# Convolution stage: kernels of up to eight images mixed as block products and kept in DRAM, two convolutions in one slot

## Chip, cores, metric

One core of a Trainium2 chip runs the whole program in one launch. The metric is the device time of that launch in microseconds; the time before is the median of three runs. Engines are named as the profile names them: PE is TensorE, DVE is VectorE, ACT is ScalarE, POOL is GpSimd, SP issues the transfers.

## What is computed

Four stages run one after the other on 32 images of 64 channels and 32 x 32 pixels: a convolution block, a mixture of experts, an involution, a second mixture of experts. Only the first is touched by the change. Cut to what matters:

```python
def _L0_conv_ref(x, router_w, router_b, w1, w2, g1, b1, m1, v1, g2, b2, m2, v2):   # x is (32, 64, 32, 32)
    def _cond_conv(x, w_bank, r):
        k = jnp.einsum('be,eoihw->boihw', r, w_bank)      # one 3x3 kernel per image, from 8 experts
        def one(xb, kb):
            return jax.lax.conv_general_dilated(xb[None], kb, window_strides=(1, 1), padding=[(1, 1), (1, 1)], ...)[0]
        return jax.vmap(one)(x, k)
    r = jax.nn.sigmoid(jnp.mean(x, axis=(2, 3)) @ router_w.T + router_b)
    out = jax.nn.relu(_bn(_cond_conv(x, w1, r), g1, b1, m1, v1))
    out = _bn(_cond_conv(out, w2, r), g2, b2, m2, v2)
    return jax.nn.relu(out + x)
...
x = x + _L0_conv_ref(_ln_c(x), ...)        # _ln_c: normalized over the channels of each pixel
```

So each image is normalized, its channel means give eight shares between 0 and 1, the shares mix two banks of eight kernels (64 x 64 x 3 x 3) into the image's two kernels, and the image runs through two convolutions.

## The kernel before

`conv_stage` is one block with a program for each engine; semaphores order them. An image lies as 128 partitions (64 channels, twice: upper and lower half of the rows) by 512 columns. Each image n passes through these steps, named by their functions:

- SP loads the image into `x_cm` (two tiles); PE transposes it (`turn_rows`), ACT copies it out (`copy_rows`), DVE sums (`row_sums`), POOL subtracts the mean (`norm`), ACT squares, DVE sums the squares (`row_squares`), POOL takes the power -0.5 and scales (`norm`); PE transposes back into `cm_bank` (`turn_normed`).
- ACT copies `cm_bank` with its sum (`copy_n`) and writes its float16 part into a bordered tile, DVE the rest (`split_n`): an operand is a high and a low float16 part. The sum goes through DVE (`route`), PE (`router`), DVE (`route_logits`) and ACT (`sigmoid`) and becomes eight shares in `mix_pair`.
- Mixing, per image: DVE sums four expert terms for the first kernel (`mix1`) and two for the second (`mix2`), POOL builds `mixers` from the shares, and PE adds up halves of the experts with these as weights (L1210, L1212, L1220, float32, 288 columns). ACT and DVE split the result into high and low float16 (`w1_high`, `w1_low`, `w2_high`, `w2_low`).
- `conv1`: 9 taps x high and low x two halves, 36 matmuls of 512 columns into `c1_bank`, two halves side by side on 64 columns of the array each. ACT (`relu1`) and DVE (`split_act`) write `bordered2`. `conv2` is the same into `c2_bank`; then `scale2` on DVE, `relu2` on ACT, `add_residual` on POOL, `turn_out` on PE, `copy_out` on ACT, `store` on SP.

The order on each engine is written out by hand in `sample`: on PE, for image i, `conv1(i)`, `turn_rows(i + 3)`, `turn_out(i - 1)`, `mix2(i + 1)`, `conv2(i)` with `turn_normed(i + 2)` after its third tap and `mix1(i + 1)` after its sixth, then `router(i + 2)`. `over_samples` writes out the first two and last four images and loops over the others in pairs. Every engine takes its instructions strictly in this order, so what is queued behind a wait waits too.

Of the kernel before, what the change touches and what calls it, by code (L numbers as in the profile page):

```python
# [773 lines left out]
def conv_stage(nc, x, out_rows, weights, samples, semaphores):  # L774

# [4 lines left out]
    cols = taps * 64  # L786

    with ExitStack() as ctx:
# [6 lines left out]
        def sem(label):  # L795
# [4 lines left out]
        twin = sb("twin", [128, 128])  # L800
        bank1 = sb("bank1", [128, experts // 2, cols])
        bank2 = sb("bank2", [128, experts // 2, cols])
        bn_in = sb("bn_in", [128, 8])
        bn_var, bn_scale, bn_shift = sb("bn_var", [128, 2]), sb("bn_scale", [128, 2]), sb("bn_shift", [128, 2])
        router_w, router_b = sb("router_w", [128, experts]), sb("router_b", [128, experts])
        mean_ones = sb("mean_ones", [128, 128])
        consts = sb("consts", [128, 4, 8])
        x_cm = [sb(f"x_cm{q}", [128, 512]) for q in range(2)]
# [3 lines left out]
        centred, squared, normed = (sb(f"norm{n}", [128, 512]) for n in range(3))  # L812
        n_half = [sb(f"n_half{q}", [128, 512]) for q in range(2)]
        n_new, n_sum = sb("n_new", [128, 512]), sb("n_sum", [128, 1])
        bordered1 = [sb(f"bordered1{q}", [128, width, width], F16) for q in range(2)]
        bordered2 = sb("bordered2", [128, width, width], F16)
        router_z, logits = sb("router_z", [128, experts]), sb("logits", [128, experts])
        mix_pair = sb("mix_pair", [128, experts // 2])
        mixers = sb("mixers", [128, 2, 128])
        part1, part2 = sb("part1", [128, cols]), sb("part2", [128, cols])  # L820
        w1_hi, w1_lo, w2_hi, w2_lo = ([sb(f"w{n}{q}", [128, cols], F16) for q in range(2)] for n in range(4))
# [5 lines left out]
        loaded, filled, bordered = sem("loaded"), sem("filled"), sem("bordered")  # L827
        bn_step, bn_ready = sem("bn_step"), sem("bn_ready")
        x_in = [sem(f"x_in{q}") for q in range(2)]
        half_in = [sem(f"half_in{q}") for q in range(2)]  # L830
        out_done = [sem(f"out_done{q}") for q in range(2)]
        rows_turned, rows_ready, sums, variances = sem("rows_turned"), sem("rows_ready"), sem("sums"), sem("variances")
        norm_step, centred_ready, squared_ready = sem("norm_step"), sem("centred_ready"), sem("squared_ready")
        normed_ready, cm_turned, n_ready, n_hi_ready = sem("normed_ready"), sem("cm_turned"), sem("n_ready"), sem("n_hi_ready")
        n_kept = sem("n_kept")
        bordered1_ready = sem("bordered1_ready")
        z_ready, router_mm, logits_ready = sem("z_ready"), sem("router_mm"), sem("logits_ready")
        pair_ready, mixers_ready, part2_step = sem("pair_ready"), sem("mixers_ready"), sem("part2_step")
        part1_step, mixed1, w1_hi_ready, w1_ready = sem("part1_step"), sem("mixed1"), sem("w1_hi_ready"), sem("w1_ready")
        mixed2, w2_hi_ready, w2_ready = sem("mixed2"), sem("w2_hi_ready"), sem("w2_ready")  # L840
# [4 lines left out]
        loads = [(identity[:, :], weights["identity"]), (twin[:, :], weights["twin"]), (bank1[:, :, :], weights["bank1"]),  # L845
                 (bank2[:, :, :], weights["bank2"]), (bn_in[:, :], weights["bn"]), (router_w[:, :], weights["router_w"]),
                 (router_b[:, :], weights["router_b"])]
# [3 lines left out]
        def _(sp):  # L851
# [4 lines left out]
            def load_x(n, q):  # L856
                at_least(sp, rows_turned, n - 1)
                load_halves(x_cm[q], n, x_in[q])

            def load_half(n, q):  # L860
                at_least(sp, summed_ready, n - 1)
                load_halves(x_half[q], n, half_in[q])

            def store(i, q):
                sp.wait_ge(out_ready, i + 1)
                sp.dma_start(out_rows[i], out[q][:, :]).then_inc(out_done[q], 16)

            def sample(i, q, half, first, left):
                if left > 3:
                    load_x(i + 4, q)  # L870
                if left:
                    load_half(i + 1, 1 - q)
                if not first:
                    store(i - 1, 1 - q)

            load_x(0, 0)
            load_x(1, 1)
            for dst, src in loads:
                sp.dma_start(dst, src).then_inc(loaded, 16)
            load_half(0, 0)  # L880
            load_x(2, 0)
            load_x(3, 1)
            over_samples(sp, samples, sample)
            store(samples - 1, (samples - 1) % 2)
# [4 lines left out]
        def _(pool):  # L889
# [3 lines left out]
            nc.gpsimd.memset(mean_ones[:, :], 1.0 / 1024).then_inc(filled, 1)  # L893
            for tile in (*bordered1, bordered2):
                nc.gpsimd.memset(tile[:, :, :], 0.0).then_inc(bordered, 1)
            pool.wait_ge(filled, 5)
            pool.wait_ge(loaded, 16 * len(loads))

            kinds = bn_in[:, :].rearrange("p (n k) -> p k n", k=4)
            nc.gpsimd.tensor_scalar(bn_var[:, :], kinds[:, 3, :], 1.0, eps_bn, ALU.mult, ALU.add).then_inc(bn_step, 1)  # L900
            pool.wait_ge(bn_step, 1)
# [26 lines left out]
            def add_residual(i, q, half):  # L928
                pool.wait_ge(relued_ready, i + 1)
                pool.wait_ge(half_in[q], half * 32 + 32)  # L930
                at_least(pool, out_turned, i)
                nc.gpsimd.tensor_tensor(summed[:, :], relued[:, :], x_half[q][:, :], ALU.add).then_inc(summed_ready, 1)

            def make_mixers(n):

                pool.wait_ge(pair_ready, n * 2 + 2)
                at_least(pool, mixed2, n)
# [834 lines left out]
```

## Time and profile before

| | us |
|---|---|
| median of 3 runs (3845.68 to 3847.73) | 3846.58 |
| profiled execution, its own time | 3847.28 |
| its span, first to last instruction | 3845.5 |
| convolution stage, start to the next stage's first transfer | 529.56 |
| PE busy in the whole span | 3551.6 (92%) |
| DVE, ACT, POOL busy in the whole span | 2576.4, 1838.7, 1691.5 |

The sum of the prediction is made against the profiled execution; its own time is 1.8 us above its span, and 0.70 us above the median. The convolution stage is the first seventh of the span. Times in the rows are microseconds from the start of the span. A timeline row gives start, duration, engine, line, operation, out<-in, shapes and count; in brackets the idle time before it and what ended it. A matmul in float32 shows as two records.

### The profile page before, as it was taken

What the parts mean: (1) busy time and instruction counts of PE and PEld (TensorE: products, weight loads), DVE (VectorE), ACT (ScalarE), POOL (GpSimd) and SP (SyncE); (2) the same over time, 40 slices, a digit from 0 to 9 for tenths busy, and PEclk for the clock granted to TensorE, in tenths of its full rate; (3) what the DMA queues carried; (4) which work ended last, traced back from release to release, by engine and by line L of the source; (5) the groups of instructions that cost most, each with busy time, mean ns of one, the idle gap of its engine ahead of it and who ended that gap; (6) DMA issues with size and microseconds to landing.
All of it is one profiled execution on the core that took longest, in us unless ns stands there. A gap on an engine that the chain in (4) does not pass through costs nothing. (4 is left out here: it accounts for less than half of the span.)

```text
span 3845.5 us, 81269 instructions
## 1 busy us (share of the span) xinstructions
PE 3551.6 (92%) x27552; PEld 1462.4 (38%) x27552; DVE 2576.4 (67%) x4657; ACT 1838.7 (48%) x3213; POOL 1691.5 (44%) x1762
## 2 busy tenths in 40 slices
PE   5999969999999999999996899999699999999998
PEld 3555533333333333333332344444333333333333
DVE  5888858888888888888885566665344444444443
ACT  3555534444444444444443223232466666666665
POOL 4555524444444444444444233331454445445543
PEclk9999989999999999999998999999899999999999
DMA  1111134444444444444443677775333333333332
GB/s 65 50 56 50 51 103 106 106 106 106 106 106 106 106 106 106 106 106 106 106 103 80 110 119 116 117 118 91 90 92 85 72 86 91 88 73 82 91 92 53
DMA packets 244203, 356.38 MB, mean 93 GB/s; under 512 B 131248, under 2 KB 138288, under 8 KB 243376
## 3 DMA queue, kind: packets, MB, share of 16 engines
q1 hardware_dynamic: 239408, 345.65, 40.5%
q10 hardware_dynamic: 4608, 8.39, 0.8%
q8 instruction: 99, 1.62, 0.2%
q14 instruction: 88, 0.72, 0.1%
HBM read 308.09 MB, written 45.83 MB: 92 GB/s over the span
## 5 line engine op out<-in xcount | busy, mean ns | idle before, releaser
L338 POOL TENSOR_TENSOR F_total<-F_total,F_weighted 128x512 f32<-128x512 f32 x640 | 814.1, 1272 | 1310.1 <-DVE F_weighted L554 789.8
L687 PE MATMUL F_h_bank<-F_xs,F_w_hi 128*128 128x512 f16 x3072 | 1171.2, 381 | 27.5 <-DVE F_hidden L533 23.7
L688 PE MATMUL F_h_bank<-F_xs,F_w_lo 128*128 128x512 f16 x3072 | 1166.0, 380 | 0.0
L698 PE MATMUL F_o_bank<-F_hidden,F_w_out 128*64 128x512 f32 x4096 | 1005.7, 606 | 19.9 <-DVE F_hidden L533 17.2
L399 ACT ACTIVATE F_silu<-F_h_bank 128x512 f32<-128x512 f32 x1024 | 608.6, 597 | 799.6 <-PE F_h_bank L688 796.2
L533 DVE TENSOR_TENSOR F_hidden<-F_silu,F_h_bank 128x512 f32<-128x512 f32 x1024 | 685.6, 685 | 169.5 <-ACT F_silu L399 162.9
L395 ACT ACTIVATE F_hidden<-F_h_bank,F_b 128x512 f32<-128x512 f32 x1024 | 646.4, 686 | 317.1 <-PE F_h_bank L688 313.5
L687 PEld LDWEIGHTS F_h_bank<-F_xs,F_w_hi 128*128 128x128 f16 x3072 | 300.4, 98 | 662.8 <-issue 258.8
L1537 DVE TENSOR_TENSOR C_products<-C_y_bank,C_t 128x512 f32<-128x512 f32 x512 | 318.0, 684 | 223.3 <-PE C_y_bank L1599 223.3
L698 PEld LDWEIGHTS F_o_bank<-F_hidden,F_w_out 128*64 128x64 f32 x4096 | 242.7, 136 | 548.9 <-issue 415.8
L688 PEld LDWEIGHTS F_h_bank<-F_xs,F_w_lo 128*128 128x128 f16 x3072 | 301.0, 98 | 262.1 <-issue 2.2
L551 DVE SCALAR_TENSOR_TENSOR F_weighted<-F_o_bank,F_b,F_gate_bc 128x512 f32<-128x512 f32 x192 | 143.9, 749 | 339.7 <-PE F_o_bank L698 339.3
L554 DVE TENSOR_TENSOR F_weighted<-F_o_bank,F_gate_bc 128x512 f32<-128x512 f32 x448 | 305.5, 688 | 28.2 <-PE F_o_bank L698 11.8
L1229 PE MATMUL A_c_bank<-A_bordered,A_w 128*64 128x512 f16 x2304 | 280.1, 388 | 2.6 <-DVE A_bordered L1128 2.2
L1599 PE MATMUL C_y_bank<-C_windows,C_band_hi 32*64 32x512 f16 x4096 | 252.6, 382 | 24.1 <-DVE C_products L1537 11.9
L1599 PE MATMUL C_y_bank<-C_windows,C_band_lo 32*64 32x512 f16 x4096 | 236.0, 378 | 0.0
L1485 ACT ACTIVATE C_out<-C_j_bank 32x512 f32<-32x512 f32 x128 | 75.5, 590 | 218.9 <-PE C_j_bank L1623 216.6
L1229 PEld LDWEIGHTS A_c_bank<-A_bordered,A_w 128*64 128x64 f16 x2304 | 123.0, 110 | 130.3 <-issue 32.8
L1599 PEld LDWEIGHTS C_y_bank<-C_windows,C_band_hi 32*64 32x64 f16 x4096 | 102.6, 104 | 109.2 <-DVE C_products L1537 55.0
L1623 PE MATMUL C_j_bank<-C_products,C_sum_j 128*32 128x512 f32 x1024 | 136.4, 605 | 0.6 <-DVE C_products L1537 0.6
L458 DVE TENSOR_TENSOR F_xs<-F_x_bank,F_xs 64x512 f16<-64x512 f32 x128 | 88.2, 689 | 66.7 <-ACT F_xs L370 64.7
L454 DVE TENSOR_REDUCE F_row<-F_norm 128x8 f32<-128x512 f32 x64 | 43.6, 682 | 112.7 <-ACT F_norm L365 112.7
(173 smaller groups left out, 3810.5 us busy)
## 6 DMA issues: line engine op xcount, KB each, us to landing
F_gate_bc<-gate_rows SPq DMA_DIRECT2D x768, 256.0 KB, 6.5
C_windows<-padded SPq DMA_DIRECT2D x256, 152.0 KB, 5.6
A_x_cm<-in_x SPq DMA_DIRECT2D x64, 128.0 KB, 2.7
A_x_half<-in_x SPq DMA_DIRECT2D x64, 128.0 KB, 2.6
rows<-A_out SPq DMA_DIRECT2D x32, 256.0 KB, 2.0
F_x_ln<-rows SPq DMA_DIRECT2D x32, 256.0 KB, 11.5
F_x<-rows SPq DMA_DIRECT2D x32, 256.0 KB, 5.3
rows<-F_y SPq DMA_DIRECT2D x32, 256.0 KB, 5.6
```

The source lines that it names most:

```text
L338: nc.gpsimd.tensor_tensor(total[:, c, :], total[:, c, :], weighted[:, k % 2, :], ALU.add).then_inc(added, 1)
L395: nc.scalar.activation(hidden[:, u % ring, :], h_bank[:, u % 4, :], ACT.Gelu, bias=b1[:, w:w + 1]).then_inc(hidden_ready, 1)
L399: nc.scalar.activation(silu[:, u % 4, :], h_bank[:, u % 2, :], ACT.Silu).then_inc(silu_ready, 1)
L533: nc.vector.tensor_tensor(hidden[:, u % ring, :], silu[:, u % 4, :], h2_bank[:, u % 3, :], ALU.mult).then_inc(hidden_ready, 1)
L551: ins = nc.vector.scalar_tensor_tensor(dst, o_bank[:, g % 2, :], b2[:, k:k + 1], gate_bc[q][:, k, c * 512:c * 512 + 512], ALU.add, ALU.mult)
L554: ins = nc.vector.tensor_tensor(dst, o_bank[:, g % 2, :], gate_bc[q][:, k, c * 512:c * 512 + 512], ALU.mult)
L687: nc.tensor.matmul(dst, w_hi[m][:, w:w + 128], cols, start=True, stop=False)
L688: nc.tensor.matmul(dst, w_lo[m][:, w:w + 128], cols, start=False, stop=True).then_inc(h2_ready if m else h1_ready, 1)
L698: last = nc.tensor.matmul(o_bank[64 * e:64 * e + 64, g % 2, :], w_out[:, column(u), :], hidden[:, u % ring, :], start=n < 2, stop=n >= upp ...
L1229: last = nc.tensor.matmul(bank[64 * h:64 * h + 64, :], weight[:, tap * 64:tap * 64 + 64], image[:, 16 * h + dy:16 * h + dy + 16, dx:dx + 3 ...
L1537: nc.vector.tensor_tensor(products[:, (4 * k + r) % 8, :].rearrange("p (k c) -> p k c", c=16), y_bank[:, r, :].rearrange("p (k c) -> p k c ...
L1599: last = nc.tensor.matmul(y_bank[64 * s:64 * s + 64, r, :], weight[rows, (4 * g + d) * 64:(4 * g + d) * 64 + 64], group_of(q, rows, s, d, ...
```

## The change

- **Mixing in groups.** The images form six groups (2, 2, 4, 8, 8 and 8). The bank lies as 128 partitions (two convolutions x 8 groups of input channels x 8 experts) by 4608 columns (8 input channels x 9 taps x 64 output channels), in 9 pieces of 512. One small matmul per image (`router`) gives its shares on all partitions; `spread_shares` puts the shares of a group into a block pattern of 128 x 16 per image (`own_part`); nine matmuls (`mix`, up to 128 x 128 by 512 columns, float32) give the kernels of the whole group, in two halves of `mix_bank`. ACT and DVE split each piece (`kernels_high`, `kernels_low`), SP stores it to a DRAM tensor `kernels`, and loads each image's two kernels from there into a ring of three (`load_w`).
- **Order.** In slot t PE runs `conv1(t)` and then `conv2(t - 1)`, each in thirds, with the transposes, the router and the mixing between them; the output of image t - 2 is finished in the same slot. The norm of an image runs two steps ahead of its transpose back, and images are normalized up to twelve ahead (`ring`): six before the first slot, two per slot in slots 0 to 5, one after that. Groups are mixed before the first slot and in slots 0, 2, 6, 14 and 22. There is no loop; all slots are written out.
- **Loads.** Image 0 and the identity come first, then small tiles, then the bank in three parts. `x_cm` is a ring of four, `normed`, `bordered2` and `n_sum` are rings of two, `n_half` and `bordered1` of twelve. POOL clears six bordered tiles (three before), DVE eight.
- **Gone.** `twin`, `mixers`, `part1`, `part2`, `mean_ones`, `keep_n` and `n_new`, `route`, `route_logits`, `make_mixers`.

The diff, cut to its core:

```diff
+    pieces = 9
+    ring = 12
+    group_start = (0, 2, 4, 8, 16, 24, samples)
+    first_steps = 6
+    mixed_in_slot = {0: 1, 2: 2, 6: 3, 14: 4, 22: 5}
+    def steps_of(t):
+        return (2 * t + 6, 2 * t + 7) if t < 6 else (t + 12,)
...
         @block.sync
+            def load_w(i):
+                at_least(sp, c2_done, i - 2)
+                sp.wait_ge(kernels_out, 160 * (group_of(i) + 1))
+                for part, tiles in enumerate((w_hi, w_lo)):
+                    source = kernels[part, i].rearrange("(k o) (c x) -> (o c) k x", k=2, c=8)
+                    for copy in range(2):
+                        sp.dma_start(tiles[i % 3][64 * copy:64 * copy + 64, :, :], source).then_inc(w_in[i % 3], 16)
+            def store_kernels(g, those):
...
+                for at in those:
+                    upto = min(pieces, at + 2)
+                    span = slice(at * 512, upto * 512)
+                    sp.wait_ge(k_hi_ready, g * pieces + upto)
+                    sp.dma_start(kernels[0, first:last].rearrange("n c x -> (n c) x")[:, span], k_hi[0:used, span]
+                                 ).then_inc(kernels_out, 16)
...
+            for n in range(first_steps):
+                load_x(n + 4)
+                if n == 3:
+                    store_kernels(0, (0, 2))
+            store_kernels(0, (4, 6, 8))
+            load_w(0)
+            for t in range(samples + 2):
+                g = mixed_in_slot.get(t)
+                if t + 1 < samples:
+                    load_w(t + 1)
+                load_x(steps_of(t)[0] + 4)
+                if g:
+                    store_kernels(g, (0, 2, 4))
+                if 1 < t + 1 < samples + 1:
+                    load_half(t)
+                if t > 1:
+                    store(t - 2)
+                if g:
+                    store_kernels(g, (6, 8))
+                if t < 6:
+                    load_x(steps_of(t)[1] + 4)
...
         @block.scalar
+            def kernels_high(g, those):
+                for j in those:
+                    act.wait_ge(mixed, g * pieces + j + 1)
+                    at_least(act, kernels_out, 160 * g)
+                    nc.scalar.activation(k_hi[0:used, j * 512:j * 512 + 512], mix_bank[0:used, j % 2, :], ACT.Copy
+                                         ).then_inc(k_hi_ready, 1)
...
+            act.wait_ge(bn_ready, 1)
+            for t in range(samples + 2):
+                if t > 1:
+                    relu2(t - 2)
+                kernels_high(g, (0, 1))
+                copy_rows(n[0])
+                kernels_high(g, (2,))
+                copy_n(n[0] - 2)
+                square(n[0])
+                if t < samples:
+                    relu1(t)
+                kernels_high(g, (3, 4))
+                sigmoid(n[0] - 2)
+                kernels_high(g, (5,))
+                if t < 6:
+                    copy_rows(n[1])
+                if t > 1:
+                    copy_out(t - 2)
+                kernels_high(g, (6, 7))
+                if t < 6:
+                    copy_n(n[1] - 2)
+                    square(n[1])
+                kernels_high(g, (8,))
...
         @block.vector
+            def spread_shares(g):
+                dve.wait_ge(share_ready, group_start[g + 1])
...
+            for t in range(samples + 2):
+                if g:
+                    spread_shares(g)
+                if t > 1:
+                    scale2(t - 2)
+                kernels_low(g, (0, 1))
+                row_sums(n[0])
+                kernels_low(g, (2,))
+                split_n(n[0] - 2)
+                row_squares(n[0])
+                if t < samples:
+                    split_act(t)
+                kernels_low(g, (3, 4, 5))
...
         @block.tensor
+            def mix(g, those):
+                for j in those:
+                    pe.wait_ge(spread_ready, g + 1)
+                    at_least(pe, k_lo_ready, g * pieces + j - 1)
+                    nc.tensor.matmul(mix_bank[0:used, j % 2, :], spread[:, 0:used // 16, :].rearrange("p n c -> p (n c)"),
+                                     bank[:, j * 512:j * 512 + 512], start=True, stop=True).then_inc(mixed, 1)
...
-            def sample(i, q, half, first, left):
-                conv1(i, q)
-                if left > 2:
-                    turn_rows(i + 3, 1 - q, half + (1 + q))
-                if not first:
-                    turn_out(i - 1)
-                if left:
-                    mix2(i + 1)
-                conv2(i, q, left)
...
+            for n in range(first_steps):
+                if n == 2:
+                    pe.wait_ge(loaded, 16 * len(loads))
+                turn_rows(n)
+                turn_normed(n - 2)
+                router(n - 2)
+                if n == 3:
+                    pe.wait_ge(bank_in, 48)
+                    mix(0, range(5))
+                if n == 4:
+                    mix(0, range(5, pieces))
+            for t in range(samples + 2):
+                g = mixed_in_slot.get(t)
+                n = steps_of(t)
+                conv1(t, thirds[0])
+                mix(g, (0, 1))
+                turn_rows(n[0])
+                conv1(t, thirds[1])
+                mix(g, (2,))
+                turn_normed(n[0] - 2)
+                conv1(t, thirds[2])
+                mix(g, (3, 4))
+                conv2(t - 1, thirds[0])
+                router(n[0] - 2)
+                mix(g, (5,))
+                if t < 6:
+                    turn_rows(n[1])
+                if t > 1:
+                    turn_out(t - 2)
+                conv2(t - 1, thirds[1])
+                mix(g, (6, 7))
+                if t < 6:
+                    turn_normed(n[1] - 2)
+                conv2(t - 1, thirds[2])
+                mix(g, (8,))
+                if t < 6:
+                    router(n[1] - 2)
```

## Rows read from the trace of the kernel before

**Rows 1.** Stretches: length; busy (count) of PE, PEld, DVE, ACT, POOL; clock, DMA, GB/s

```profile
40.00:60.00 20.00, 12.10 (x61) 7.07 (x62) 7.54 (x15) 7.11 (x14) 10.24 (x13) 0.66 0.15 47
...
240.00:280.00 40.00, 39.80 (x287) 22.18 (x284) 34.05 (x46) 21.54 (x43) 22.28 (x23) 1.00 0.15 46
...
516.00:519.00 3.00, 1.50 (x14) 0.82 (x16) 1.39 (x2) 1.20 (x2) 0.00 (x0) 1.00 0.22 87
```

**Rows 2.** Timeline of PE, one image of the steady stretch

```profile
304.72 4.16 PE L1229 MATMUL A_c_bank<-A_bordered,A_w 128*64 128x512 f16 x36
308.82 0.66 PE L1184 MATMUL A_psum<-A_identity,A_x_cm 128*128 128x128 f32 x4
309.31 0.64 PE L1256 MATMUL A_psum<-A_identity,A_summed 128*128 128x128 f32 x4
310.02 1.21 PE L1210 MATMUL A_mix_bank<-A_bank,A_mixers 128*128 128x288 f32 x4
...
313.10 1.51 PE L1229 MATMUL A_c_bank<-A_bordered,A_w 128*64 128x512 f16 x12
314.54 0.66 PE L1193 MATMUL A_psum<-A_identity,A_norm 128*128 128x128 f32 x4
315.12 1.51 PE L1229 MATMUL A_c_bank<-A_bordered,A_w 128*64 128x512 f16 x12
316.57 1.24 PE L1220 MATMUL A_mix_bank<-A_part,A_twin 128*128 128x288 f32 x4
317.74 1.51 PE L1229 MATMUL A_c_bank<-A_bordered,A_w 128*64 128x512 f16 x12
...
319.51 4.16 PE L1229 MATMUL A_c_bank<-A_bordered,A_w 128*64 128x512 f16 x36
```

**Rows 3.** Timeline, end of the stage: last convolution, next stage's first transfer

```profile
517.50 4.16 PE L1229 MATMUL A_c_bank<-A_bordered,A_w 128*64 128x512 f16 x36 [2.24 <-DVE A_bordered L1128]
...
529.56 0.34 SPq L218 DMA_DIRECT2D F_x_ln<-rows  x1
```

**Rows 4.** Timeline of ACT and DVE around copy_n, split_n, relu1 and split_act

```profile
300.43 0.60 ACT L972 ACTIVATE A_n_new<-A_psum 128x512 f32<-128x512 f32 x1 [1.38 <-PE A_psum L1193]
...
301.70 1.42 DVE L1075 TENSOR_TENSOR A_bordered<-A_psum,A_bordered 64x512 f16<-64x512 f32 x2
...
308.93 0.75 ACT L1008 ACTIVATE A_c_bank<-A_c_bank,A_bn_shift,A_bn_scale 128x512 f32<-128x512 f32 x1 [2.04 <-PE A_c_bank L1229]
...
310.34 1.42 DVE L1128 TENSOR_TENSOR A_bordered<-A_c_bank,A_bordered 64x512 f16<-64x512 f32 x2 [0.24 <-ACT A_bordered L1013]
```

**Rows 5.** Timeline of POOL, first and last step of the norm of image 0

```profile
16.83 0.20 POOL L912 TENSOR_TENSOR A_row<-A_row,A_consts 128x8 f32<-128x8 f32 x1 [0.70 <-DVE A_row L1065]
...
21.91 1.04 POOL L925 TENSOR_TENSOR A_norm<-A_norm,A_row 128x512 f32<-128x512 f32 x1
```

**Rows 6.** Groups by line, 0 to 900: busy, mean ns of one, idle before

```profile
L932 POOL TENSOR_TENSOR A_summed<-A_relued,A_x_half 128x512 f32<-128x512 f32 x32 | 47.0, 1470 | 32.4 <-ACT A_relued L1019 32.4
...
L895 POOL MEMSET A_bordered<- 128x1156 f16 x3 | 3.1, 1064 | 0.0
```

**Rows 7.** Timeline of PE: first transposes and first convolution

```profile
14.18 1.12 PE L1184 MATMUL A_psum<-A_identity,A_x_cm 128*128 128x128 f32 x4 [14.18 <-DMA A_router_b<-in_l_conv_router_b]
...
50.49 6.51 PE L1229 MATMUL A_c_bank<-A_bordered,A_w 128*64 128x512 f16 x36
```

**Rows 8.** DMA issues of the page: count, KB each, us to landing

```profile
C_windows<-padded SPq DMA_DIRECT2D x256, 152.0 KB, 5.6
A_x_cm<-in_x SPq DMA_DIRECT2D x64, 128.0 KB, 2.7
...
rows<-A_out SPq DMA_DIRECT2D x32, 256.0 KB, 2.0
```

**Rows 9.** Instructions of tile A_x_half: ns to issue, min/median/max

```profile
L854 SPq DMA_DIRECT2D A_x_half<-in_x x64: 466/468/602, 7.3 to 500.3; - x64
```

**Rows 10.** Tile F_gate_bc, 540 to 1500: its transfers

```profile
DMA to landing us min/median/max: 3.4/7.5/12.8
```

More of the change, by code:

```diff
@@ L878, in _ @@
+            load_halves(x_cm[0], 0, x_in[0])
+            sp.dma_start(identity[:, :], weights["identity"]).then_inc(identity_in, 16)
+            for n in range(1, 4):
+                load_x(n)
             for dst, src in loads:
                 sp.dma_start(dst, src).then_inc(loaded, 16)
[L880 to L884, printed above, removed]
+            for n in range(3):
+                span = slice(n * 3 * 512, (n + 1) * 3 * 512)
+                sp.dma_start(bank[:, span], weights["bank"][:, span]).then_inc(bank_in, 16)
@@ L942, in sample @@
-            def sample(i, q, half, first, left):
-                if left > 2:
-                    norm(i + 3)
-                add_residual(i, q, half)
-                if left > 1:
-                    make_mixers(i + 2)
-            for n in range(2):
-                norm(n)
-                make_mixers(n)
-            norm(2)
-            over_samples(pool, samples, sample)
+                nc.gpsimd.tensor_tensor(summed[:, :], relued[:, :], x_half[i % 2][:, :], ALU.add).then_inc(summed_ready, 1)
@@ L1019, in relu2, with copy_out @@
                 nc.scalar.activation(relued[:, :], scaled[:, :], ACT.Relu, bias=bn_shift[:, 1:2]).then_inc(relued_ready, 1)
-            def copy_out(i, q, half):
+            def copy_out(i):
                 act.wait_ge(out_turned, i + 1)
-                at_least(act, out_done[q], half * 16)
-                nc.scalar.activation(out[q][:, :], out_bank[:, :], ACT.Copy).then_inc(out_ready, 1)
-            def sample(i, q, half, first, left):
-                relu1(i)
-                if left > 2:
-                    copy_rows(i + 3)
-                if not first:
-                    copy_out(i - 1, 1 - q, half - 1 + q)
-                if left:
-                    w2_high(i + 1, 1 - q)
-                if left > 1:
-                    copy_n(i + 2, q)
-                if left > 2:
-                    square(i + 3)
-                if left:
-                    w1_high(i + 1, 1 - q)
-                relu2(i)
-                if left > 1:
-                    keep_n(i + 2, q)
-                    sigmoid(i + 2)
@@ L1045, in _ @@
-            for n in range(2):
+                at_least(act, out_done[i % 2], i // 2 * 16)
+                nc.scalar.activation(out[i % 2][:, :], out_bank[:, :], ACT.Copy).then_inc(out_ready, 1)
+            act.wait_ge(loaded, 16 * len(loads))
+            for n in range(first_steps):
                 copy_rows(n)
+                copy_n(n - 2)
                 square(n)
-                copy_n(n, n)
-                keep_n(n, n)
-                sigmoid(n)
-                if n == 0:
-                    w2_high(0, 0)
-                    w1_high(0, 0)
@@ new lines, in kernels_low @@
+            def kernels_low(g, those):
+                if g is None:
+                    return
+                used = 16 * (group_start[g + 1] - group_start[g])
+                for j in those:
+                    span = slice(j * 512, j * 512 + 512)
+                    dve.wait_ge(k_hi_ready, g * pieces + j + 1)
+                    nc.vector.tensor_tensor(k_lo[0:used, span], mix_bank[0:used, j % 2, :], k_hi[0:used, span], ALU.subtract
+                                            ).then_inc(k_lo_ready, 1)
@@ L1215, in mix1 @@
[L1215 to L1222 removed]
+                if not 0 <= n < samples:
+                    return
+                pe.wait_ge(n_ready, n + 1)
@@ L1662, in next_stage @@
         semaphores.clear()
-    conv_stage(nc, x, rows[0], stages["l0_conv"], samples, semaphores)
+    conv_stage(nc, x, rows[0], kernels, stages["l0_conv"], samples, semaphores)
     next_stage()
```

423 lines of the change are left out of this document (182 added, 241 removed).

## The prediction

> **What bounds the kernel now.** I read the busy time by stretches first. In the convolution stage TensorE is busy for 39.80 of 40 us at the full granted clock, the other engines are far below that, and DMA runs at 0.15 of its share [rows 1]. So this stage is bound by TensorE's queue, and a change is worth what it takes out of that queue, less what it lets stand idle. Next I read the queue of one image on the timeline [rows 2]. From one start of the first convolution to the next pass 14.79 us: 4.10 first convolution (304.72 to 308.82), 0.49 turn_rows, 0.71 turn_out, 3.08 mix2, 1.44 for a third of the second convolution, 0.58 turn_normed, 1.45 next third, 1.17 mix1, 1.77 last third and router (0.33 of it). No gap is left. The stage's last convolution ends at 521.66 (517.50 + 4.16) and the next stage's first transfer is issued at 529.56 [rows 3].
>
> **The plain slot.** From t = 6 on, a slot handles one image in each step. Of the 14.79 us, mix2 and mix1 go (3.08 + 1.17 = 4.25). The first convolution is now cut in thirds; three thirds of 1.44 instead of 4.10 add 0.22. Router, transposes and second convolution remain. TensorE's queue is then 14.79 - 4.25 + 0.22 = 10.76 us. What DVE, ACT and POOL lose with the old mixing (the bank products, two of the splits, keep_n, make_mixers) is off the path and gives nothing by itself; nor do the larger rings and the loop written out, since no gap stands in rows 2 for them to close.
>
> Do the others keep up? Times within a slot: the second convolution of the slot before ends at 0; scale2, relu2 and the residual add (1.47 on POOL [rows 6]) are over by 3.1, and turn_out wants them at 7.3. turn_rows ends at 2.0, turn_normed at 4.05, the first convolution at 5.5. copy_n starts at 4.15, and split_n ends 2.69 later (300.43 to 303.12 [rows 4]) at 6.8. ACT then squares and reaches relu1 at 6.65; from there to the end of split_act pass 2.83 (308.93 to 311.76 [rows 4]): 9.5. The next first convolution needs this c1_bank at 10.76: **1.3 us of slack**. POOL's norm takes 6.12 from mean to normalized tile (16.83 to 22.95 [rows 5]), and with ACT's copy_n in its middle about 7.4: from 3.6 to 11.0. The next add comes at 12.5. So TensorE still binds. I take 10.76 and bound it by 10.4 (transposes at 0.49 as in turn_rows) and 11.2 (a third of the slack lost with every wait).
>
> **The blocks.** A block product has two passes (float32) of 512 columns. mix2 has 12 passes of 288 columns in 3.08, mix1 4 in 1.17; the difference gives 0.239 per pass and 0.21 for the break. At 512 columns a pass is 0.425. Nine blocks: 18 x 0.425 = 7.65, and six breaks x 0.21, together 8.9 us per group, where eight images paid 8 x 4.25 = 34 until now [rows 2]. The mix wait (two halves of mix_bank, freed by ACT's k_hi and DVE's k_lo) stands in front of turn_out and the second convolution: the sixth block needs k_lo of the fourth, which on DVE is behind split_act, at about 13.3 where TensorE arrives at 12.2. That is a 1.2 us wait per plain mixing slot: 10.76 + 8.9 + 1.2 = 20.9.
>
> **Before the first convolution** (50.49 now). Now everything waits until 14.18 for the last small load, queued behind both banks [rows 7]. The change loads image 0 and identity first, and ACT waits for four small tiles, behind 13 issues on SP of up to 0.60 and a landing of 2.0 to 2.7 [rows 8, 9]: 10.4. Image 0 then takes the 7.6 it takes now from the end of its transposes (15.30 [rows 7]) to its normalized tile (22.95 [rows 5]), and POOL norms the others at 6.3 each with the hand-over: 18.0, 24.4, 31.3 (a batch norm step in between), 37.4. Shares of images 0 and 1 are there at 33.6; five blocks follow, the first two at half clock (1.7 each): to 43. copy_rows, row_sums of image 4 are queued behind their k_hi and k_lo on ACT and DVE, so POOL stands idle from 37.4 to 44 and ends image 4 at 50.0, image 5 at 57.6. The other four blocks end at 50.8. SP has waited at load_x(9) for turn_rows(5) until 49.9; eight issues of 0.47 to 0.60 later it is 53.8, the stores land at 55.8 (2.0 [rows 8]), load_w(0) issues four in 2.0 and lands 2.7 later: the first convolution starts at **60.4**. bn_ready, moved behind the sixth norm, comes at 58.5, and ACT and DVE, which wait there for it, are in time. Bounds: 55 (all blocks at full clock, nothing behind the x loads) and 69 (small loads at 14.2 as today, load_w landing in 5.6 like the windows). The DVE memsets are hidden ahead of 10.4: eight times 1.06, POOL's price [rows 6], ends at 9.3; from half of that to a quarter more it costs 0 to 1.
>
> **Slots 0 to 6.** A double slot adds turn_rows, turn_normed and a router (0.58 + 0.58 + 0.33): 12.25. Slot 0 has no second convolution and no turn_out (7.24), slot 1 no turn_out (11.54), four have 12.25, slot 6 has 10.76, three mix (26.7): 105.2 of TensorE work. Waits, walked through queue by queue: 2.4 because slot 0 starts at half clock (the same convolution now takes 6.51 [rows 7] for 4.16 [rows 3]); sixth block 2.7, 1.2 and 1.1; spread_shares waits for the last sigmoid of its group, with scale2 queued behind it on DVE and TensorE waiting for it, 1.5 and 1.0; router in slots 4 and 5 waits 0.7 and 1.3 for copy_n, because POOL needs two norms and an add (about 15) where TensorE needs 12.3, and the slack of two images is used up there. Together 11.9, so **117.1**; I bound the waits by 0 and 24.
>
> **The sum.** 60.4 + 117.1 = 177.5. Slots 7 to 13: 7 x 10.76 = 75.3. Slot 14: 20.9. Slots 15 to 19: 53.8. Slots 20, 21 without turn_rows: 20.4. Slot 22 without norm work, mixing: 18.5. Slots 23 to 31, 9 x 9.1 = 81.9 (no norm work, fewer breaks). Slot 32: second convolution 4.3 and 2.3 of waiting for the add. Sum 277.4: the last convolution ends at 454.9, not 521.66. The tail is the same chain. That is 66.8 us less: 3847.28 - 66.8 = 3780.5; the median lies 0.7 below the profiled execution: **3780**.
>
> **Weights by way of DRAM.** SP's load_w(t+1) waits for the second convolution two images back, at the start of slot t; behind it stand load_x, kernel stores, load_half and store, all wanted a slot or more later. Four transfers of 144 KB are issued in 2.0 and land 2.7 (x_cm) to 5.6 (windows, 152 KB) later [rows 8]: at 5 to 8 of 10.76, covered. For the first image of a group the stores come first: last k_lo 1.5 into the slot, landed at 4, load_w landed at 9; the slack is 1.7.
>
> The Trainium skill speaks against that path: Perfetto Trace Analysis, section DMA Optimizations, says that transfers under 2 KB carry a large overhead each, and these rows have 1,152 bytes. By it the landing would lie at or above the windows' end of my bounds; the sum only moves where it passes the slot, which is the rival below.
>
> **The clock.** The granted clock was partly 0.50 in 40 to 60 [rows 1], after TensorE had done little but transposes; it stayed 1.00 in 516 to 519, with TensorE busy for 1.50 of 3 us and a wait of 2.24 in it [rows 1, 3]. My longest wait inside the slots is 2.7, so I leave the clock high there; rival (e) is the other case.
>
> The Trainium skill, TensorE: Matmul & The Clock Gate, section Why this matters for your kernels, warns that idle gaps between bursts of matmuls send the array back to half clock; that is (e), and the 1.00 of rows 1 beside the wait of rows 3 speaks against it.
>
> **Rivals.** (a) *The chain through ACT and DVE binds the plain slots*, not TensorE: the slack of 1.3 is gone and slots take 12.3. Against: split_act ends at 9.5. For: it rests on ACT's order square, relu1, and one late hand-over moves all of it. Some 20 slots x 1.5 = 30: 3810. Chance 0.15. (b) *The waits in slots 0 to 6 don't arise and the start is at 55*: 11.9 + 5.4 less: 3763. Chance 0.12. (c) *The blocks run one by one*, each waiting for k_hi and k_lo in the queues of ACT and DVE (two blocks per 2.5 us and whatever stands ahead), 9 more per mixing slot: 5 x 9 = 45: 3825. The mixing then gives little of what it promises. Chance 0.08. (d) *Slower: load_w comes late in every slot.* If it lands later than the slot, the slot is as long as the load. F_gate_bc, 256 KB a transfer out of DRAM, landed in 3.4 to 12.8 [rows 10]; with 12.8 load_w would be in at 14.9: 16 plain slots + 4.1, nine short + 5.8, four double + 2.5, together 128: 3909. It turns into a loss from about 12.8 into the slot on (66.8 / 32 = 2.1 over 10.76). Against: eight of those transfers, 2 MB, were in flight, here 0.6 MB. Chance 0.05. (e) *The clock falls in the four longest waits of slots 0 to 6*, and each time a convolution runs at half speed, 6.51 for 4.16: 4 x 2.35 = 9.4 more: 3790. Chance 0.05.
>
> **How the numbers follow.** My forecast has 0.55, with 3764 to 3800 of its own. All low bounds together: 3780 - 5 - 12 - 9 = 3754; all high: 3780 + 9 + 12 + 11 = 3812. I take 3758 to 3812, which holds the forecast, (a), (b) and (e). About 0.2% is what a measurement here can tell from no change; only (d) loses: slower 0.05, same 0.01, faster 0.94.
>
> **What would show it.** Starts of the first convolution 10.8 apart in slots 8 to 13 with TensorE busy over 0.98; 20 to 22 in slots 14 and 22; first start near 60; waits of TensorE for k_lo of 1 us in mixing slots; w_in never the releaser in plain slots. A first start beyond 70, plain slots beyond 11.5, or w_in as the releaser make it wrong.

## The result and the profile after

The changed kernel takes **3777.35 us** (four runs, 3772.76 to 3780.24) where the kernel before takes 3847.09: a ratio of 0.9818, with a 95% interval from 0.9801 to 0.9835. The prediction was 3780. The profiled execution of after has 3776.3 us of its own; the sum of the prediction, made against the profiled execution of before, was 3780.5.

I split the span at the first memset of each stage on POOL (start, duration, engine, line, what). In before the first border falls on the same instant as the transfer in [rows 3], 529.56. The kernel before:

```profile
2085.97 0.21 POOL L1405 MEMSET C_consts<- 128x8 f32 x4 [4.93 <-POOLq L1661]
2698.05 0.25 POOL L277 MEMSET F_consts<- 128x8 f32 x5 [46.49 <-POOLq L1661]
```

The changed kernel:

```profile
span 3774.5 us, 79100 instructions
...
451.69 0.25 POOL L277 MEMSET F_consts<- 128x8 f32 x5 [5.04 <-POOLq L1686]
...
2007.95 0.21 POOL L1429 MEMSET C_consts<- 128x8 f32 x4 [5.37 <-POOLq L1686]
...
2627.03 0.25 POOL L277 MEMSET F_consts<- 128x8 f32 x5 [52.02 <-POOLq L1686]
```

| stage | before | after | difference |
|---|---|---|---|
| convolution | 529.6 | 451.7 | -77.9 (predicted -66.8) |
| first feed-forward | 1556.4 | 1556.3 | -0.1 |
| involution | 612.1 | 619.1 | **+7.0** (its code is unchanged) |
| second feed-forward | 1147.5 | 1147.5 | 0 |

So the forecast came out close by luck, because two misses point in opposite directions: the stage gained 11.1 more than predicted, and 7.0 went to a stage that the diff does not touch.

**Plain slots.** The stretches of after that answer to the middle row of [rows 1] (length; busy and count of PE, PEld, DVE, ACT, POOL; clock, DMA, GB/s) and TensorE's timeline of one slot, to [rows 2]:

```profile
200.00:240.00 40.00, 40.00 (x336) 20.80 (x335) 18.92 (x27) 24.94 (x48) 21.60 (x27) 1.00 0.44 135
```

```profile
224.52 4.16 PE L1235 MATMUL A_c_bank<-A_bordered,A_w 128*64 128x512 f16 x36
228.61 0.66 PE L1196 MATMUL A_psum<-A_identity,A_x_cm 128*128 128x128 f32 x4
229.19 1.51 PE L1235 MATMUL A_c_bank<-A_bordered,A_w 128*64 128x512 f16 x12
230.64 0.65 PE L1207 MATMUL A_psum<-A_identity,A_normed 128*128 128x128 f32 x4
231.22 2.83 PE L1235 MATMUL A_c_bank<-A_bordered,A_w 128*64 128x512 f16 x24
233.99 0.38 PE L1216 MATMUL A_psum<-A_n_sum,A_router_w 128*128 128x1 f32 x2
234.23 0.71 PE L1265 MATMUL A_psum<-A_identity,A_summed 128*128 128x128 f32 x4
```

TensorE is busy for the whole 40 us, and a slot takes 10.35 (224.52 to 234.87), not 10.76. The six thirds stand in runs of 36, 12 and 24 matmuls: wherever a third of one convolution meets a third of the other nothing stands between.

The slots behind the last mixing, 22:

```profile
367.24 5.48 PE L1235 MATMUL A_c_bank<-A_bordered,A_w 128*64 128x512 f16 x48 [0.71 <-issue]
...
373.32 8.13 PE L1235 MATMUL A_c_bank<-A_bordered,A_w 128*64 128x512 f16 x72
...
382.06 2.17 PE L1235 MATMUL A_c_bank<-A_bordered,A_w 128*64 128x512 f16 x18
```

From 24 on a slot is 72 matmuls and a turn_out, 8.74 (373.32 to 382.06).

**Start, and one wait.** Rows of TensorE before and in slot 0, answering to [rows 7], then the sixth block of slot 14:

```profile
33.77 3.21 PE L1227 MATMUL A_mix_bank<-A_bank,A_spread 128*32 128x512 f32 x4 [3.76 <-DVE A_spread L1123]
...
59.18 2.77 PE L1235 MATMUL A_c_bank<-A_bordered,A_w 128*64 128x512 f16 x12 [8.79 <-DMA A_w<-kernels]
...
74.36 1.89 PE L1227 MATMUL A_mix_bank<-A_bank,A_spread 128*32 128x512 f32 x2 [2.46 <-DVE A_k_lo L1135]
76.18 1.12 PE L1196 MATMUL A_psum<-A_identity,A_x_cm 128*128 128x128 f32 x4
...
260.77 1.10 PE L1227 MATMUL A_mix_bank<-A_bank,A_spread 128*128 128x512 f32 x2 [1.00 <-DVE A_k_lo L1135]
```

The first convolution starts at 59.18. After the wait of 2.46 two passes take 1.89, in slot 14 after 1.00 they take 1.10, and the four transposes 1.12 instead of 0.66: TensorE is at its lower clock again (60 to 80 us have a granted clock of 0.82).

**The involution stage.** Waits of TensorE (what, in total, times, longest), and the queue that brings TensorE's instructions (packets, MB). Before:

```profile
PE C_y_bank L1599 <- issue: 0.5, 1, 0.5
...
q8 instruction: 99, 1.62, 0.2%
```

After, with the first and the last of the four waits on its timeline:

```profile
PE C_y_bank L1623 <- issue: 8.1, 4, 2.7
...
q8 instruction: 116, 1.90, 0.2%
...
2102.73 0.41 PE L1623 MATMUL C_y_bank<-C_windows,C_band_lo 32*64 32x512 f16 x6 [2.70 <-issue]
...
2595.95 0.41 PE L1623 MATMUL C_y_bank<-C_windows,C_band_lo 32*64 32x512 f16 x5 [2.66 <-issue]
```

The 7 us are these waits. "issue" means that the profile shows nothing that ended a wait. All four stand in the middle of an image's tap products, where the program has no wait for an engine or a transfer. Two stand where TensorE goes through its loop for the first time, two in the images written out behind the loop; the passes between have none.

### The profile page after: what moved, and what is told of

The parts are those of the page before. It is cut to its first block and busy times, and to the rows that moved or that the text cites. A ratio compares the mean times of both kernels' runs of the same rounds, so it can differ in the third digit from the quotient of the medians.

```text
span 3774.5 us, 79100 instructions
## 1 busy us (share of the span) xinstructions
PE 3469.9 (92%) x27148; PEld 1383.8 (37%) x27148; DVE 2370.3 (63%) x4405; ACT 1806.2 (48%) x3139; POOL 1622.5 (43%) x1732
## 3 DMA queue, kind: packets, MB, share of 16 engines
q10 hardware_dynamic: 4608, 8.39, 0.8%
```

## Experiments

**Where TensorE's code lies.** Counted in the built programs (a float32 product counts four, each other matmul or transpose two) TensorE has 25,429 instructions before and 29,684 after: 99.3 and 116.0 times 256, and q8 brought 99 and 116 packets, about 16 KB each (1.62 and 1.90 MB). So one packet is taken as a piece of 256 instructions. The involution code starts 0.58 into such a piece before, and 0.21 into one after. Two kernels swap these places.

```diff
+            for _ in range(48):      # 80 in the kernel before, with its own tiles
+                nc.tensor.matmul(c1_bank[0:64, 0:1], w_hi[0][:, 0, 0:64],
+                                 bordered2[0][:, 0, 0:1], start=True, stop=True)
```

> The changed kernel with 48 matmuls of one column more on TensorE, after the last turn_out of the convolution stage. They change nothing that is read; they stand in TensorE's queue while copy_out, the store and the barrier still pass (3.8 us), so by themselves they cost 0 to 1 us. They push TensorE's later code back by 96 instructions. Theory A (where TensorE's code lies): the untouched involution stage went from 612.1 to 619.1 us because its TensorE code starts elsewhere in the pieces of 16 KB in which queue q8 brings instructions (99 packets and 1.62 MB before, 116 and 1.90 MB after, that is one piece for about 256 instructions); with 96 more it stands within a piece as before the change. Then the four waits of C_y_bank on 'issue' (8.1 us) fall to about 0.5, the stage takes 612 again, and the kernel about 3770. Theory B (the data: the new tensor in DRAM, other addresses of later tiles): nothing moves, the stage keeps 619, the kernel 3777. The convolution stage is the same by both.

> The kernel before, with 80 such matmuls of one column after its last turn_out: 160 instructions more, which puts TensorE's involution code within its 16 KB piece where the changed kernel has it. No DRAM tensor is added and the convolution stage is as before. Theory A: the involution stage takes about 619 instead of 612, with 'issue' waits of C_y_bank of several us, the kernel about 3854. Theory B: 612 and 3847. A third case, that the first waits need the whole changed code and not only its place, would give something between.

Measured: the changed kernel, shifted, takes 3768.98 (3768.36 to 3770.03); the kernel before, shifted, 3852.63 beside 3846.40 (ratio 1.0016, with a 95% interval from 1.0007 to 1.0026). Waits and borders of the changed kernel, shifted:

```profile
PE C_y_bank L1625 <- issue: 0.4, 1, 0.4
...
2006.39 0.21 POOL L1431 MEMSET C_consts<- 128x8 f32 x4 [5.01 <-POOLq L1688]
...
2618.99 0.25 POOL L277 MEMSET F_consts<- 128x8 f32 x5 [46.83 <-POOLq L1688]
```

The kernel before, shifted:

```profile
PE C_y_bank L1601 <- issue: 6.2, 4, 2.9
...
2086.94 0.21 POOL L1407 MEMSET C_consts<- 128x8 f32 x4 [4.94 <-POOLq L1663]
...
2704.18 0.25 POOL L277 MEMSET F_consts<- 128x8 f32 x5 [51.89 <-POOLq L1663]
```

The stage takes 612.6 and 617.2: the changed kernel loses its waits, the kernel before, without the new tensor, gets them. The place is the cause, theory A; theory B falls. The changed kernel gained 8.4 between medians, more than the 6.5 of this stage: in the profiled execution its convolution stage is 1.9 shorter too, 1.4 of it a matter of the clock in slot 0 (see the part on the clock).

**The loop written out.**

```diff
-            over_samples(pe, samples, sample)
+            one_by_one(pe, samples, sample)
```

> The changed kernel with TensorE's loop of the involution stage written out image by image; the other engines keep their loops, the work and its order are the same, and TensorE's code of that stage starts where it starts in the changed kernel. Theory A1 (the waits on 'issue' belong to the loop: its first pass, the jump back and the way out of it): they go, the stage takes 612, the kernel 3770. Theory A2 (a piece of instructions comes late wherever its border falls badly): they stay, or repeat along the stage, which takes 619 or more.

```profile
q8 instruction: 186, 3.05, 0.4%
...
PE C_y_bank L1623 <- issue: 12.7, 10, 2.3
...
2008.65 0.21 POOL L1429 MEMSET C_consts<- 128x8 f32 x4 [5.36 <-POOLq L1686]
...
2644.83 0.25 POOL L277 MEMSET F_consts<- 128x8 f32 x5 [47.46 <-POOLq L1686]
```

The kernel takes 3797.25 and the stage 636.2, 17.1 more than with the loop: A1 falls. 70 more pieces are brought, and the waits repeat along the stage. With those of two other lines (2.3 and 2.0) the waits on "issue" come to 17.0, where after has 8.1; waits put down to the window transfers grew as well, from 10.0 to 16.5, and why is open. So it is not the loop that costs; the waits come in code that TensorE runs through for the first time, though not at every border. The convolution stage is written out as well and has one wait on "issue", 0.7 ahead of slot 24, which is a late load_w. It gives TensorE 8 matmul records a microsecond (336 in 40 us), the involution stage 19 (12,032 in 619 us); that this rate is what matters was not tried. The Trainium skill, Runtime: NRT & Kernel Launch, section Instruction fetch mechanics, calls the crossing of such a 16 KiB border mostly hidden and takes branches for the expensive case, so that kernels prefer full unrolling; in this stage the trace says the reverse, 636.2 against 619.1.

**The second convolution in its own slot.** TensorE's order alone:

```diff
             for t in range(samples + 2):
+                conv2(t - 1, range(taps))
                 conv1(t, thirds[0])
...
-                conv2(t - 1, thirds[0])
```

> The changed kernel with one part of the change undone in TensorE's order: the second convolution of an image stands whole ahead of the next image's first one, instead of between and behind its thirds. Everything else, the blocks too, is the same. Theory (TensorE's queue binds, and the overlap hides the chain through ACT and DVE): between the end of a first convolution and its second stand only router and turn_out, 0.9 us, while relu1, copies and split_act take 2.83 [rows 4] and some hand-over; a plain slot grows from 10.35 by about 2.0 to 2.3, to 12.5, with TensorE waiting for A_bordered of split_act; 25 such slots and the others together some 60 us, the kernel about 3840. Rival: the overlap is worth little because the other engines then run ahead: slots of 10.4 to 11, the kernel below 3795.

```profile
315.73 8.30 PE L1235 MATMUL A_c_bank<-A_bordered,A_w 128*64 128x512 f16 x48 [3.81 <-DVE A_scaled L1148]
...
328.27 0.71 PE L1265 MATMUL A_psum<-A_identity,A_summed 128*128 128x128 f32 x4
333.10 7.26 PE L1235 MATMUL A_c_bank<-A_bordered,A_w 128*64 128x512 f16 x40 [4.13 <-DVE A_scaled L1148]
...
300.00:400.00 100.00, 78.99 (x472) 40.23 (x470) 30.74 (x45) 36.53 (x69) 28.71 (x36) 0.81 0.32 99
```

3956.84 (one run): far worse than expected. A slot takes 17.4 (315.73 to 333.10). I expected a wait of 2.0 to 2.3 for split_act. It is about 4, since the second convolution also waits for scale2 of the image before it, which stands behind split_act in DVE's queue. And behind each such wait the granted clock is down (0.81 in the stretch): 48 matmuls take 8.30, where 5.48 is what they take in after. 4.1 of wait and 2.8 of clock make the 7.0. So the order of after is worth more than the chain it hides; how much a better ordered serial version would lose was not tried.

**The weights without their cover.**

```diff
-                at_least(sp, c2_done, i - 2)
+                at_least(sp, c2_done, i - 1)
```

> The changed kernel with one wait of SP made stricter: load_w(i) waits for the second convolution of image i - 2 instead of i - 3, so it is issued at the end of the slot before the one that needs it, not at its start. This prices the path by way of DRAM without its cover. Theory (issue 2.0 to 2.6 and a landing of 2.9, covered by half a slot today): TensorE waits about 5 us for A_w in every slot, plain slots grow from 10.35 to about 15.3 at full clock; 31 slots, the kernel about 3930, and more (17 to 18 us a slot) if the granted clock falls in these waits as it did after the waits of 4 us in the run with the second convolution in its own slot. Rival (d) of the prediction (load_w takes 12 us or more with 1,152 byte rows): slots of 22 us and more. Both say that in the changed kernel itself the cover is whole; the landing tells by how much.

```profile
PE A_c_bank L1235 <- issue: 147.6, 30, 5.7
...
303.86 2.56 SPq L874 DMA_DIRECT2D A_w<-kernels  x4
...
308.88 2.77 PE L1235 MATMUL A_c_bank<-A_bordered,A_w 128*64 128x512 f16 x12 [5.05 <-issue]
...
326.06 2.77 PE L1235 MATMUL A_c_bank<-A_bordered,A_w 128*64 128x512 f16 x12 [5.13 <-issue]
```

3974.26 (one run): TensorE waits 4.9 us in each of 30 slots (147.6 / 30; the view names no releaser, but the start follows the four issues by 2.5). The slot shown takes 17.2: 10.35, a wait of 5.1 and some 1.7 more at a lower clock (0.88 granted from 300 to 400). The load is 5 us long; in plain slots after hides all of it. Rival (d) would need 12.8.

**One group more.**

```diff
-    group_start = (0, 2, 4, 8, 16, 24, samples)
-    mixed_in_slot = {0: 1, 2: 2, 6: 3, 14: 4, 22: 5}
+    group_start = (0, 2, 4, 8, 16, 20, 24, samples)
+    mixed_in_slot = {0: 1, 2: 2, 6: 3, 14: 4, 18: 5, 22: 6}
```

> The changed kernel with one group of eight images (16 to 23) cut into two of four, the second mixed in slot 18. Theory (nine blocks cost the same for any number of images, 8.9 us and about a microsecond of waiting): slot 18 takes 20.2 instead of 10.35, the convolution stage 9.9 more; slot 14 keeps its 20.2. Rival (the price goes with the images): slots 14 and 18 share the 9.9, nothing is added. TensorE's involution code starts 45 instructions later than in the changed kernel and 51 earlier than where it starts within a piece in the kernel before, so by theory A the involution stage can be anything from 612 to 619.

turn_normed two slots before and behind the added blocks, in this kernel, and the borders of its involution stage:

```profile
290.28 0.65 PE L1207 MATMUL A_psum<-A_identity,A_normed 128*128 128x128 f32 x4
...
320.26 0.66 PE L1207 MATMUL A_psum<-A_identity,A_normed 128*128 128x128 f32 x4
...
2014.14 0.21 POOL L1429 MEMSET C_consts<- 128x8 f32 x4 [5.36 <-POOLq L1686]
...
2623.68 0.25 POOL L277 MEMSET F_consts<- 128x8 f32 x5 [46.49 <-POOLq L1686]
```

The two slots take 29.98, where two plain ones take 20.70: nine blocks for four images cost 9.28, and for eight images 9.9 (two slots of 30.60 in after). The price is that of the group, with 0.6 of it going by the images. The convolution stage grows by only 6.5: slot 14, with four images now, is 0.6 shorter, and slot 7 starts 1.4 earlier, since the clock did not fall in slot 0. The kernel takes 3772.53 (one run), at the lower end of after's runs: the involution stage, 45 instructions later, took 609.5 without a wait on "issue".

**Moves that follow from the profile.** First SP's order alone:

```diff
             for n in range(first_steps):
+                if n == 5:
+                    store_kernels(0, (4, 6, 8))
+                    load_w(0)
                 load_x(n + 4)
```

> The changed kernel with one move on SP: the last six stores of the first two images' kernels and load_w(0) stand ahead of load_x(9), which waits for turn_rows(5), instead of behind it. Theory (prediction's start term: SP waits at load_x(9) until 49.9, measured turn_rows(5) at 48.1): the stores follow the last split at about 49, load_w(0) lands some 7 later; the first convolution starts at 55 to 57 instead of 59.18. What follows of it: by theory P (POOL's norms pace slots 1 to 6, two norms and an add in about 15 us against 12.3 of TensorE) the waits in slots 1 to 6 grow and slot 7 starts less than 2 us earlier than 175.4 + 21.64 = 197.1 - so the kernel stays within 2 us of 3777. By theory T (TensorE's work alone sets the slots) slot 7 starts 2 to 4 us earlier and the kernel gains as much.

```profile
56.37 2.77 PE L1236 MATMUL A_c_bank<-A_bordered,A_w 128*64 128x512 f16 x12 [5.62 <-DMA A_w<-kernels]
...
151.64 1.51 PE L1236 MATMUL A_c_bank<-A_bordered,A_w 128*64 128x512 f16 x12
```

The start comes 2.81 earlier, slot 6 still 2.15 earlier (153.79 in after), the stage ends 2.46 earlier; the kernel takes 3772.41. Theory T holds, if narrowly (slot 7 starts 2.15 earlier, where theory P allowed 2): the waits of slots 2 to 6 are those of after within 0.02, so POOL does not take it back; 0.6 is lost in slot 0. Of the 4.9 between the medians 2.5 is the stage's; the involution stage, at the same place, took 615.8 here.

```diff
+            warm(4)                  # float32 products into c2_bank that nobody reads
...
                 conv2(t - 1, thirds[0])
                 router(n[0] - 2)
-                mix(g, (5,))
+                if t == 0:
+                    warm(2)
...
                 if t > 1:
                     turn_out(t - 2)
+                mix(g, (5,))
```

> The changed kernel with four small moves: load_w(0) ahead of load_x(9) as in the run before (first convolution 2.8 earlier); the sixth block product behind turn_rows and turn_out instead of ahead of them, so that these 0.6 to 1.2 us run while its wait passes (waits of 2.46, 1.27, 1.00, 1.00, 0.38 now); six products that nobody reads, four between the last router of the prologue and the first convolution and two ahead of the second turn_rows of slot 0, where TensorE stands idle, so that slot 0 starts at full clock (it now has thirds of 2.77 for 1.51 and blocks of 2.83 for 1.90) and the clock does not fall at the sixth block (transposes of 1.12, blocks of 1.89 for two passes); and 36 small matmuls at the end of the stage, which put TensorE's involution code where it lies in the kernel before. Theory: conv stage -2.8 (start), -3.5 (sixth block, five times), -3.5 (clock in slot 0): about 442; involution 612; the kernel about 3760. Rival: the spread_shares and router waits of slots 1 to 6, set by POOL's norms, grow by what slot 0 gains, and the stage comes to about 447.

```profile
56.22 1.51 PE L1236 MATMUL A_c_bank<-A_bordered,A_w 128*64 128x512 f16 x12 [2.15 <-DMA A_w<-kernels]
...
441.78 0.25 POOL L277 MEMSET F_consts<- 128x8 f32 x5 [5.04 <-POOLq L1696]
```

3760.35, as expected: the convolution stage 441.8, the involution stage 612.3. Slot 0 takes 18.31 (to 74.53), not 21.92.

```diff
-            for _ in range(36):      # small matmuls at the end of the stage
+            for _ in range(11):
```

> The kernel of the four small moves with 11 instead of 36 small matmuls at the end of the convolution stage: TensorE's involution code starts 50 instructions earlier within its 16 KB piece, at the place (to one instruction) where it starts in the run with one more group, whose involution stage took 609.5 us without a wait on 'issue'. Theory A (place alone): 609.5 here too, 2.8 less than the 612.3 of the kernel with 36, the kernel 3757.5. Theory G (609.5 came with the other groups or by chance): 612 to 619, the kernel 3760 or more.

It takes 3757.39, its involution stage 609.1, as with one more group: place again. The two kernels' own times do not show the 3 us, since the kernel before, run beside each, also differs, 3847.37 and 3844.49 (ratios 0.9774 and 0.9772); the stage in the profile does. Then two more moves:

```diff
-                if t > 1:                # POOL
+                if t > 5:
                     add_residual(t - 2)
...
                 row_sums(n[0])           # DVE
+                if 1 < t < 6:
+                    add_residual(t - 2)
...
-                mix(g, (0, 1))           # TensorE
                 turn_rows(n[0])
+                mix(g, (0, 1))
```

> The same, with two more moves. The first two block products of a group stand behind turn_rows instead of ahead of it (0.6 of each spread_shares wait, 1.57 in slot 2 and 1.31 in slot 6, covered). The residual add of slots 2 to 5 is done by DVE behind row_sums instead of by POOL (1.27 us each off POOL, whose two norms and add set the router waits of 1.16 and 1.42 in slots 4 and 5). Theory (POOL sets these waits): both router waits go and the spread wait of slot 6 with them, the convolution stage is 3.5 to 4.5 shorter than without the two moves, the kernel about 3753.5. Rival (the waits are set by ACT's and DVE's queues, where the add now costs 0.7 and a wait for relu2): the router waits stay or grow, and the stage gains no more than the 1.2 of turn_rows.

```profile
144.35 0.38 PE L1225 MATMUL A_psum<-A_n_sum,A_router_w 128*128 128x1 f32 x2 [0.46 <-ACT A_n_half L1007]
147.49 1.98 PE L1236 MATMUL A_mix_bank<-A_bank,A_spread 128*128 128x512 f32 x4 [0.72 <-DVE A_spread L1124]
...
439.45 0.25 POOL L277 MEMSET F_consts<- 128x8 f32 x5 [4.64 <-POOLq L1704]
```

Of the router waits in slots 4 and 5 one is gone and the other fell from 1.41 to 0.46. The spread wait of slot 6 did not go: it fell from 1.30 to 0.72, by the 0.6 that turn_rows covers. The stage is 2.8 shorter, less than the 3.5 to 4.5 expected; the two moves were not run apart. The kernel takes **3753.26** (3752.53 to 3754.28), a ratio of 0.9762 to before (0.9748 to 0.9775): it beats both.

Involution stage against the place of TensorE's code, all kernels that keep the loop, one profiled execution each:

| place in the piece of 256 | stage, us |
|---|---|
| 0.58 (before, after shifted, four moves) | 612.1, 612.6, 612.3 |
| 0.38 to 0.39 (one group more, the last two) | 609.5, 609.1, 608.8 |
| 0.21 (after, own slot, late and early load, before shifted) | 619.1, 615.9, 616.3, 615.8, 617.2 |

## Why the prediction was right, and where it was not

**Right: the bound.** TensorE's queue binds the plain slots, and what the mixing took out of it is the gain. Rival (a) did not come: split_act of a slot ends 9.2 into it, predicted 9.5.

**Too high: the plain slot.** The step "three thirds of 1.44 instead of 4.10 add 0.22" failed. I priced the thirds as if other work stood between all of them; 36, 12 and 24 matmuls in a row are 4.09, 1.45 and 2.77 from start to next start, 8.31 for both convolutions where I had 8.65. With a router of 0.24 instead of 0.33 that is 10.35, 0.41 less, in twelve slots; two slots without turn_rows are 0.6 shorter each than predicted, and the eight short slots behind slot 23 take 8.74 instead of 9.1. Together 9 of the 11.1 us. Slot 23 takes 9.64, where I had 9.1, since load_w(24) stands behind the kernel stores and comes 0.71 late; there the slack that I gave it did not hold.

**The start.** 59.18, predicted 60.4. The six normalized tiles end at 17.6, 24.1, 30.9, 36.9, 48.8 and 56.3, predicted 18.0, 24.4, 31.3, 37.4, 50.0 and 57.6. SP stood at load_x(9) as described; the run that moves it shows the price, 2.8 us.

**Slots 0 to 6** took 116.25, predicted 117.1. The waits stand where they were put: sixth block 2.46, 1.27, 1.00 (predicted 2.7, 1.2, 1.1), spread_shares 1.49 and 1.30 (1.5 and 1.0), routers 1.15 and 1.41 (0.7 and 1.3).

**The blocks.** 20.2 for slot 14, predicted 20.9; 9.9 a group, waiting included, where I had 10.1. Rival (c), 9 more per mixing slot, did not come.

**The weights.** Issued at the start of a slot, landing 2.9 later (2.7 to 3.4): in after about 6 us into a slot, predicted 5 to 8. The landing is at the low end of my bounds, 2.7 to 5.6. The Trainium skill, Perfetto Trace Analysis, section DMA Optimizations, gives transfers under 2 KB a significant overhead each. From that the prediction put the landing of these rows of 1,152 bytes at 5.6 or above; the trace has 2.9.

**The clock.** "I leave the clock high there" held for three of the four longest waits and failed, in the profiled execution of after, for the 2.46 in slot 0. The changed kernel, shifted, has the same wait at the same instant, and its clock stayed up:

```profile
74.36 1.02 PE L1227 MATMUL A_mix_bank<-A_bank,A_spread 128*32 128x512 f32 x2 [2.46 <-DVE A_k_lo L1135]
75.30 0.66 PE L1196 MATMUL A_psum<-A_identity,A_x_cm 128*128 128x128 f32 x4
```

Seven profiled executions have this wait (2.46 or 2.47). Behind it the clock fell in three (after, written out, early load) and stayed in four (after shifted, own slot, late load, one group more). So the length of the wait alone does not decide, and the row of 2.24 on which I rested the step was too thin. Where the clock fell it cost 1.4: from this block to slot 1 pass 6.74 in after and 5.32 in after shifted. Beside the own-slot and late-load runs, where the clock fell in waits of 3.8 to 5.1, rival (e) is a real mechanism.

**Missed: another stage.** "The tail is the same chain" holds up to the end of the convolution stage (7.9 behind the last convolution in both kernels) and for the work of the stages behind it, but not for their time. With the convolution stage written out the program has 4,255 more TensorE instructions, which moved the involution code within its pieces and cost 7.0 in the profiled execution of after; the four other kernels with the code at that place have 3.7 to 5.2 more than before. No term and no rival had this.

## What to carry to other kernels

When a stage is written out, compare the length of the untouched stages too, and look at waits on "issue" in dense code behind it: a few dozen idle matmuls moved such a stage by 3 to 7 us here. Price a piece of work by what stands next to it in the new order; here a split cost time only where something stood in the split. Work that is moved behind other work to hide a chain saves the chain and, as the own-slot run shows, the clock that would fall in its wait.

## What was not expected of the hardware

The same involution code, in the same loop, takes 608.8 to 619.1 us by where it starts among the 16 KB pieces of TensorE's instructions; written out it takes 636.2. With its code at 0.21 the changed kernel ran from 3772.8 to 3780.2, shifted from 3768.4 to 3770.0. Which border falls late, and why at 0.21 and not at 0.38, was not tried. Between 0.58 and 0.38 the stage differs by 3 us, of which waits on "issue" are 1.0 to 1.6; the rest is open. The same wait of TensorE, 2.46 us at the same block, brought the clock down in three of seven executions.
